# Half of tile 12's projection moved behind the value products of tile 15, and the last projection, its result and its store split into two column halves

## The edit

Half `q` = 1 of tile 12's projection is issued after tile 15's gate and value products, instead of after tile 14's. ScalarE's `outcome_of(12)` moves from the start of its work on tile 15 to the end of it, and the store of tile 12 moves behind the transposes of tile 15. The projection of tile 15 is made in two column halves of 256, in two banks, with 32 matmuls of 256 columns instead of 16 of 512; each half has its own scaling instruction on VectorE and its own store. `quantise_hidden` and `forward` on VectorE are as before.

```diff
+        last_bank = (B6[:, 0:D // 2], B01[:, 0, 0:D // 2])
...
 # SyncE
                 turn_hidden(t, t % 2, t // 2)
-                if t >= 2:
+                if 2 <= t != NT - 2:
                     store(t - 2, t % 2)
+                if t == NT - 1:
+                    store(NT - 4, 0)
             store(NT - 2, 0)
-            store(NT - 1, 1)
+            for f in range(2):
+                half = slice(f * D // 2, f * D // 2 + D // 2)
+                sp.wait_ge(f_x3, 3 + f)
+                sp.dma_start(out_t[NT - 1][:, half], XA[:, NT - 1, half]).then_inc(l_out[1], 16)
             for k in range(2):
-                sp.wait_ge(l_out[k], 16 * (NT // 2))
+                sp.wait_ge(l_out[k], 16 * (NT // 2 + k))
...
 # ScalarE
             def forward(t, s, i):
-                if old(t, 3):
+                if old(t, 3) and young(t, NT - 1):
                     outcome_of(t - 3, 1 - s)
...
             for t in range(NT - 4, NT):
                 forward(t, t % 2, t // 2)
+            outcome_of(NT - 4, 0)
             hidden_whole(NT - 1, 1, NT // 2 - 1, halves=1)
...
 # TensorE
                 gate_val(t, s, 1, i)
-                if old(t, 2) and young(t, NT - 1):
+                if old(t, 2) and young(t, NT - 2):
                     project(t - 2, s, i - 1, 1)
...
             for t in range(NT - 4, NT):
                 forward(t, t % 2, t // 2)
-            for t in range(NT - 3, NT):
+            project(NT - 4, 0, NT // 2 - 2, 1)
+            for t in range(NT - 3, NT - 1):
                 for q in range(2):
                     project(t, t % 2, t // 2, q)
+            pe.wait_ge(f_x3, 1)
+            for f in range(2):
+                half = slice(f * D // 2, f * D // 2 + D // 2)
+                for c in range(HC):
+                    if f == 0 and c % 8 == 0:
+                        pe.wait_ge(l_hT[1][c // 8], 16 * (NT // 2))
+                    mm = pe.matmul(last_bank[f], hqT[:, 1, c, :], w2T[:, c, half], start=(c == 0), stop=(c == HC - 1))
+                mm.then_inc(f_o, 1)
...
 # VectorE
             result(NT - 2, 0)
-            result(NT - 1, 1)
+            for f in range(2):
+                half = slice(f * D // 2, f * D // 2 + D // 2)
+                dve.wait_ge(f_xb, NT)
+                dve.wait_ge(f_hs, 4 * NT)
+                dve.wait_ge(f_o, NT + f)
+                dve.scalar_tensor_tensor(out=XA[:, NT - 1, half], in0=last_bank[f], scalar=ah[:, 1, 4:5], in1=XA[:, NT - 1, half],
+                                         op0=ALU.mult, op1=ALU.add).then_inc(f_x3, 1)
```

## The computation

```python
def bit_linear(x, w, b):
    gamma_x = clip(max(|x|, axis=-1), 1e-5)            # one scale for each row
    x_dq = clip(round(x * 127 / gamma_x), -128, 127) * gamma_x / 127
    gamma_w = clip(mean(|w|), 1e-5)
    w_dq = clip(round(w / gamma_w), -1, 1) * gamma_w   # ternary weights
    return x_dq @ w_dq.T + b

x = x + tanh(g_xattn) * attention(layernorm(x), ctx)    # (4, 512, 512)
h = layernorm(x)                                        # rows of 512
hidden = silu(bit_linear(h, gate_w, gate_b)) * bit_linear(h, val_w, val_b)   # rows of 2048
x = x + tanh(g_ffn) * bit_linear(hidden, out_w, out_b)  # rows of 512
```

## Baseline

| | before |
|---|---|
| median of 3 runs | 482.33 us (481.79 to 482.45) |
| the profiled execution's own time | 482.51 us |
| span of the profile | 480.7 us |
| TensorE busy | 463.6 us (96%) |
| VectorE busy | 394.8 us (82%) |
| ScalarE busy | 299.4 us (62%) |
| GpSimd busy | 123.4 us (26%) |
| granted TensorE clock | 1.0 |

### One profiled run, no edit

How to read it: one execution, slowest core, us unless ns; L and a number is a source line. 1 busy time by engine, 2 the same in 40 slices (tenths; PEclk the granted TensorE clock), 3 DMA queues, 4 the chain that set the end, 5 groups by cost and what they waited for, 6 DMA issues and landing times.

```text
span 480.7 us, 7115 instructions
## 1 busy us (share of the span) xinstructions
PE 463.6 (96%) x2344; PEld 229.8 (48%) x2358; DVE 394.8 (82%) x730; ACT 299.4 (62%) x429; POOL 123.4 (26%) x183
## 2 busy tenths in 40 slices
PE   7998999999799999999999998999999999999996
PEld 7776784433344444544554443344444444444442
DVE  2388687656868999999999998999998989888783
ACT  3665997655754888888866766544555544555440
POOL 0000000002222222222333231234544444443510
PEclk9999999999999999999999999999999999999999
DMA  9997000047566999999969854142443344433424
GB/s 264 336 391 301 1 0 1 0 164 278 184 207 174 230 268 226 288 241 240 259 155 210 184 149 76 37 80 57 96 100 79 81 94 91 93 82 80 101 68 109
DMA packets 120381, 73.00 MB, mean 152 GB/s; under 512 B 96160, under 2 KB 102816, under 8 KB 119840
## 3 DMA queue, kind: packets, MB, share of 16 engines
q1 hardware_dynamic: 119520, 72.31, 57.8%
q10 hardware_dynamic: 832, 0.33, 0.3%
HBM read 45.61 MB, written 4.19 MB: 104 GB/s over the span
## 4 chain that ended last, share of the span: by engine, by line
PE 57%; DVE 26%; ACT 10%; issue 4%; DMA 2%; POOL 1%; ACTq 0%; DVEq 0%; POOLq 0%
PE B L986 21%; PE B L1011 10%; DVE RA L1176 7%; PE B L870 5%; PE B L839 4%; ACT RA L603 3%; PE B L897 3%; PE B L925 3%; DVE ssum L1258 3%; DVE RA L1168 3%; PE B L978 2%; ACT RA L610 2%; DVE smax L1230 1%; PE B L781 1%; PE B L762 1%
## 5 line engine op out<-in xcount | busy, mean ns | idle before, releaser
L986 PE MATMUL B<-GA,RA 128*128 128x512 bf16 x512 | 116.2, 380 | 0.0
L925 PE MATMUL B<-VA,RA 128*128 128x512 f16 x384 | 85.5, 379 | 2.4 <-DVE RA L1168 2.4
L897 PE MATMUL B<-GA,RA 128*128 128x512 f16 x384 | 86.2, 379 | 1.1 <-DVE RA L1251 1.1
L986 PEld LDWEIGHTS B<-GA,RA 128*128 128x128 bf16 x512 | 47.5, 98 | 59.9 <-issue 7.3
L711 ACT ACTIVATE GA<-B,unscale 128x512 f32<-128x512 f32 x64 | 43.1, 685 | 34.3 <-PE B L986 30.6
L897 PEld LDWEIGHTS B<-GA,RA 128*128 128x128 f16 x384 | 37.1, 98 | 48.2 <-issue 5.0
L925 PEld LDWEIGHTS B<-VA,RA 128*128 128x128 f16 x384 | 37.4, 98 | 45.9 <-issue 3.4
L1011 PE MATMUL B<-VA 128*128 128x512 bf16 x242 | 56.8, 379 | 1.8 <-DMA VA<-VA 1.0
L1323 DVE SCALAR_TENSOR_TENSOR VA<-B,unscale,GA 128x512 f32<-128x512 f32 x64 | 47.0, 746 | 13.2 <-PE B L986 10.8
L435 POOL TENSOR_TENSOR RA<-RA,rsum 128x1024 f32<-128x1024 f32 x16 | 36.2, 2262 | 82.6 <-DVE rsum L1262 82.6
L1011 PEld LDWEIGHTS B<-VA 128*128 128x128 bf16 x256 | 25.0, 98 | 31.5 <-DVE XA L1371 1.5
(11 more groups left out here) (138 smaller groups left out, 689.1 us busy)
## 6 DMA issues: line engine op xcount, KB each, us to landing
RA<-L_ffn_gate_w SPq DMA_DIRECT2D x16, 512.0 KB, 4.6
RA<-L_ffn_out_w SPq DMA_DIRECT2D x16, 512.0 KB, 4.7
RA<-L_ffn_val_w SPq DMA_DIRECT2D x16, 512.0 KB, 4.8
VA<-L_xattn_Wq SPq DMA_DIRECT2D x4, 1024.0 KB, 12.7
XA<-L_xattn_Wo SPq DMA_DIRECT2D x4, 1024.0 KB, 13.6
XA<-x SPq DMA_DIRECT2D x4, 1024.0 KB, 9.6
out<-XA SPq DMA_DIRECT2D x16, 256.0 KB, 2.2
VA<-L_xattn_w_kc_q SPq DMA_DIRECT2D x4, 384.0 KB, 5.0
```

Of the source, the lines that this page charges most:

```text
L897: mm = pe.matmul(B01[:, half, :], xnT[:, s, xp, m, :], GA[:, gp, m, b, 512 * half:512 * half + 512], start=(n == 0), stop=(n == 3 * DM - 1))
L925: mm = pe.matmul(B45[s][:, :], probT[:, s, pp, j, :], VA[:, b, vp, j, :], start=(j == 0 and n == 0), stop=(j == NJ - 1 and n == 2))
L986: mm = pe.matmul(bank, xqT[:, s, m, :], w[:, c // 2, 2 * (c % 2):2 * (c % 2) + 2, :, m, :], start=(first and m == 0), stop=(not first and ...
```

## Measured

New time over old: 1.008, so slower.

With the change the kernel takes 486.32 us (median of 7 runs, 484.13 to 487.45); before it took 482.01 us in the 7 runs beside them (481.73 to 483.62). The ratio is 1.008 with a 95% interval of 1.0065 to 1.0096: the change makes the kernel slower.

A forecast was written before the change was run, and what follows sets the result against it. The prediction took tile 15's chain (last products, VectorE's multiply, maximum and rounding, transposes, last projection) as the bound at the end; +3.0 - 0.4 + 0.2 = +2.8 us gave 485.1 us, 8 times in 10 between 484.4 and 486.5.

The forecast's parts named there:

- The held write: VectorE's write of tile 14's scale waits for `outcome_of(12)`, slipping 4.0 us; tile 15's third multiply and last projection follow 3.0 us late.
- The clock: At the last projection, a clock falling in TensorE's longer idle time, about 4 us, would add to the sum; no size given.
- The column halves: In tile 15's last projection: matmuls perhaps 0.2 us more, last scaling from 0.75 to about 0.45 us, half store 0.1 less.
- The rival: VectorE's write not held: transposes 1.0 us earlier, halves save 0.2, time 481.1 us; chance 0.04 of faster by over 0.2%.

## Afterwards

### Why the prediction was right in direction and range, and low in its sum

The forecast was 485.1 us, 8 times in 10 between 484.4 and 486.5; 486.32 us was measured.

**The main cause.** The change moved the reader of a scale to a later place and left the write that must wait for this reader where it was. VectorE writes tile 14's scale over tile 12's in the middle of its work on tile 15, and must wait until `outcome_of(12)` has read it; with the move that reader waits for half a projection behind tile 15's products. VectorE idled 4.80 us there, where it had idled none. The last projection began 2.58 us later for it, and TensorE's clock halved in the wait. With the scale in a column of its own, and the rest of the change kept, the kernel took 480.81 us against 481.77 before (ratio 0.998, 0.997 to 0.9989); with the change as it is, it took 486.32 us against 482.01.

**The held write.** The prediction said that the write at 462.66 would slip by 4.0 us to 466.65 and the third multiply by 3.0 us to 468.0. It slipped to 466.36 and 467.62, so by 3.7 and 2.6 us. The mechanism was as forecast and its size 0.4 us too large. About 0.15 us of that is a shift of the whole trace that was there ahead of the change (ScalarE opens a gate of tile 14 at 453.55 instead of 453.72). Most of the rest is the moved half projection, which the prediction put at 464.0 to 465.9; its result was ready for the reader at 465.64.

**The clock: the step that failed.** The prediction saw that TensorE would idle about 4 us (it did 3.63), but left a fall of the clock out of its sum and named it only as something that "would add to it". In the profiled execution it was the largest term, +2.94 us: the granted clock fell to 0.50 at about 475.4, and the last projection took 6.55 us instead of 3.61. With matmuls of no use filling that wait and the write still held, the clock stayed at 1.00, the projection took 3.92 us, and the kernel 484.30 us; with the move alone, and no halves, it was at 0.50 again, and the kernel took 486.99 us against 481.77 before. Without the clock the forecast of +2.8 us was good: the kernel that kept TensorE busy was 2.5 us over before. The changed kernel was 4.3 us over it in the median, so the missing term was worth about 1.8 us there.

The Trainium skill, "TensorE: Matmul & The Clock Gate", section "What's actually happening", says that the throttled state is the default and that activity lifts it. By that rule the projection behind a long wait starts slow and recovers under way, and this trace agrees: 0.50 from 475.50 to 482.00, and 0.99 from 482.50 on, when the projection was nearly over.

The clock did not cost the same in every execution. The seven runs of the changed kernel had mean granted clocks between 0.993 and 1.0. The fastest, 484.13 us, was the one at 1.0; the slowest, 487.45 us, was at 0.993, and the others, 485.05 to 486.66 us, at 0.993 or 0.996. A term that comes or goes with the execution spreads the times: they lay 3.3 us apart, against 1.9 us before. That the median lies inside the range, 0.2 us below its upper end, is in part luck: no term of the sum stood for the clock, and three of the seven executions lie outside the range, 484.13 us below it and 486.66 and 487.45 us above it.

**The column halves.** The prediction had them at -0.2 us altogether: 0.2 us more for the matmuls and 0.4 us less behind them. Alone they measured 481.61 us against 481.77, which can't be told from no change; by the profiles the matmuls cost 0.34 us more and the end gains 0.59 us, 0.27 of it the shorter scaling. The reason given for the extra cost, that the first half asks sooner for the second transpose, is what the trace shows: a wait of 0.40 us for it inside the first half. The mechanism was right and both sizes were a little small.

**The gain without the wait.** The rival, that the write isn't held and the time is 481.1 us, was rejected for the change as made, and rightly. Made true by the extra column, it gave 480.81 us, close to its price. Its reason was only partly right: it let the third multiply come 1.0 us earlier, all of VectorE's idle time there, and it came 1.94 us earlier. It overlooked that VectorE's own work ahead of the multiply would end earlier too (the write stood at 461.43 instead of 462.66), mainly because GpSimd's addition of tile 12's result no longer ran beside the rounding of tile 14. The start of the last projection was then bound by TensorE: it had other projections to do until 472.62, and the last one started at 472.69, 1.02 us earlier than before.

### What to carry to other kernels

When an instruction is moved back, look up every semaphore that it counts up, its reader's included, and find who waits for that count and where in its own list. Here the wait stood in code that the diff did not touch, and belonged to another tile: a slot reused every second tile. The moved half projection had a second dependant of this kind: the transposes of tile 14 overwrite the buffer that it reads, so they wait for it too and started at 465.68 instead of 461.86. They cost nothing here: with the scale in a column of its own they still started at 465.63, the matmuls of tiles 13 and 14 ran without a recorded wait, and the kernel was faster than before.

When a chain slips and leaves TensorE idle for some microseconds ahead of work on the critical path, put a term for the halved clock into the sum: here the same 32 matmuls took 6.55 us, nearly all of it at 0.50, and 3.92 us at 1.00. Price it as a term that may or may not come, and widen the range upward by it.

### What the runs showed of the hardware that had not been expected

**The length of the idle time did not alone decide when the clock fell.** Idle times of 0.43 us (with TensorE kept busy) and 1.03 us (before) ahead of the last projection left it at 1.00. In the changed kernel it fell about 2.8 us after the last matmul ahead of the gap (which ended at 472.66), and with the move alone about 2.4 us after (471.65, then 1.00 until 474.05). The clock after the very last matmul can be read as well. In the kernel with the scale in its own column that matmul ended at 476.64, and 2.1 us later the clock was down; in the kernel before it ended at 477.32, and the clock was still at 1.00 when the trace ended, 3.4 us later. Two stretches of the first and one of the second:

```profile
476.65:478.75 2.10, 0.00 (x0) 0.00 (x0) 0.48 (x1) 0.00 (x0) 0.00 (x0) 1.00 0.24 82
478.80:479.50 0.70, 0.00 (x0) 0.00 (x0) 0.00 (x0) 0.00 (x0) 0.00 (x0) 0.50 0.00 0
```

```profile
477.40:480.70 3.30, 0.00 (x0) 0.00 (x0) 0.75 (x1) 0.00 (x0) 0.00 (x0) 1.00 0.21 79
```

This fits the seven runs of the changed kernel, one of which kept a mean clock of 1.0: the same program can lose the clock or keep it. What sets the moment of the fall was not tried.

**Narrow matmuls at full clock kept the full rate.** 32 matmuls of 256 columns, each with a weight load of its own, took 3.95 us where 16 of 512 took 3.61. In the kernel with the halves alone, the second 16 of them lie between the first half's scaling at 476.20 and the second's at 477.95: 1.75 us, 109 ns each, or half of the 226 ns of a wide one (3.61 / 16). The first 16 took longer because, in the same profile, their weight loads wait 0.40 us for the second transpose.

**A VectorE rounding took more than twice as long beside a GpSimd addition.** Before, two roundings of 128 x 1024 in float32 lie beside GpSimd's addition of tile 12's result:

```profile
458.86 1.27 POOL L470 TENSOR_TENSOR XA<-XA,GA 128x512 f32<-128x512 f32 x1 [7.27 <-ACT GA L697]
...
458.99 2.35 DVE L1354 TENSOR_SCALAR VA<-VA,ah 128x1024 f32<-128x1024 f32 x2
```

The same two roundings in the changed kernel, where GpSimd is idle at that time:

```profile
458.83 1.42 DVE L1371 TENSOR_SCALAR VA<-VA,ah 128x1024 f32<-128x1024 f32 x2
```

One took 1687 ns instead of about 750. With the scale in its own column the addition falls on tile 15's roundings instead, and they take 2.36 us while tile 14's take 1.42: a part of VectorE's early start, 0.94 us, goes there. It did not delay the start of the last projection, which TensorE's other work held until 472.69. But it delayed the second transpose, for which the weight loads then waited 0.40 us until 473.85; as an estimate from this wait, the stretched rounding cost up to 0.4 us there. In the changed kernel the same addition ran beside a row maximum (466.49, 1.21 us), which did not stretch (1.22 us before). The Trainium skill, "GPSIMD Engine Reference", section "Specifications", says that GpSimd shares its SBUF interfaces with VectorE, and that VectorE instructions in a 2-port mode contend with it. These traces agree in what they show, a long rounding wherever the addition lies beside it; they do not show which mode the rounding ran in, and no kernel was run that moves this addition alone, so it is read from the traces and not isolated.
